# Pair masks, signs and layer norm moved within the turns of a two-layer graph kernel

### What does this kernel compute?

```python
# layer 0
h = jnp.maximum(_layernorm(x, axis=-1), 0.0)
x = x + (adj == 1).astype(x.dtype) @ h + h
# layer 1
h = jnp.maximum(_layernorm(x, axis=-1), 0.0)
wh = h @ weight_w
e = (wh @ a_src)[:, None] + (wh @ a_dst)[None, :]
e = jax.nn.leaky_relu(e, negative_slope=0.01)
scores = jnp.where(adj > 0, e, NEG_INF)
x = x + jax.nn.softmax(scores, axis=1) @ wh + bias
```

### What does the change do?

Each of the two pairs of a turn gets its own buffer for the edges (`pair_edges` becomes a list), and the low masks are written over the signs instead of into a buffer of their own. The row of s is loaded by one transfer of 256 KB from ScalarE's queue, a turn ahead, instead of two transfers of 128 KB from SyncE's queue ahead of the matrix. The signs of a turn's first pair are taken in steps 5 and 6 of the turn before (for the first of these turns in a piece ahead of it), those of the second pair in steps 0 and 1. The first pair is split in step 1 instead of 2 and multiplied in steps 2 and 3 instead of 3 and 4. In all turns the layer norm, the transposes, the projection and what hangs on them come one step later.

```diff
-        pair_edges, pair_low = unfilled(NS - 3), unfilled(NS - 2)
+        pair_edges = [unfilled(NS - 3), unfilled(NS - 2)]
...
-        SIGN_AT, SPREAD_AT, SPLIT_AT = ((0, 1), (2, 3)), (0, 4), (2, 5)
-        MULTIPLY_AT, COPY_AT = ((3, 4), (6, 7)), (4, 7)
+        SIGN_AT, SPREAD_AT, SPLIT_AT = ((5, 6), (0, 1)), (0, 4), (1, 5)
+        MULTIPLY_AT, COPY_AT = ((2, 3), (6, 7)), (3, 7)
...   SyncE
-                    if pairs:
-                        sup, j = pairs[0]
-                        sp.wait_ge(s_stored, pairs[-1][0] * 16 + 32)
-                        sp.wait_ge(pair_signs, done(sup * 2 + j))
-                    for n, (sup, j) in enumerate(pairs):
-                        sp.dma_start(pair_s[:, n, :], s_pairs[sup, j].broadcast_to([P, 2 * P])
-                                     ).then_inc(pair_s_in, 16)
...   VectorE
-                        elif r == 1:
+                        elif r == 2:
                             centre(turn - 1)
-                        elif r == 2:
+                        elif r == 3:
                             scale(turn - 1)
-                        elif r == 5:
+                        elif r == 6:
                             take_wh(turn - 1)
...
-                    dve.wait_ge(pair_done, done(sup * 2 + j))
+                    dve.wait_ge(pair_done, done(sup * 2 + j - 1))
...
-                    nc.vector.tensor_tensor(l16, e16, g16, ALU.bitwise_and).then_inc(pair_low_ready, 1)
-                    dve.wait_ge(pair_low_ready, done(u + 1))
-                    nc.vector.tensor_tensor(e16, e16, l16, ALU.bitwise_xor).then_inc(pair_masks, 1)
+                    nc.vector.tensor_tensor(g16, e16, g16, ALU.bitwise_and).then_inc(pair_low_ready, 1)
+                    dve.wait_ge(pair_low_ready, u + 1)
+                    nc.vector.tensor_tensor(e16, e16, g16, ALU.bitwise_xor).then_inc(pair_masks, 1)
...   TensorE
-                            for g, m in ((0, pair_edges), (1, pair_low)):
+                            for g, m in ((0, pair_edges[j]), (1, pair_sign[j])):
...
-                        elif r == 3:
+                        elif r == 4:
                             turn_h(turn - 1)
-                        elif r == 4:
+                        elif r == 5:
                             project(turn - 1)
...   ScalarE
-                        wait_apart(act, pair_low_ready, done(sup * 2 + j + 1 - 2))
+                        wait_apart(act, pair_done, done(sup * 2 + j - 1))
...
+                def load_pair_s(sup):
+
+                    act.wait_ge(s_stored, sup * 16 + 32)
+                    act.wait_ge(pair_signs, done(sup * 2))
+                    act.dma_start(pair_s.rearrange("p n i -> p (n i)"), s_sups[sup].broadcast_to([P, SUPW])
+                                  ).then_inc(pair_s_in, 16)
...
-                        elif r == 1:
+                        elif r == 2:
                             root(sup)
-                        elif r == 3:
+                        elif r == 4:
                             copy_turned(sup)
-                        elif r == 4:
+                        elif r == 5:
                             copy_s(sup)
-                        elif r == 5:
+                        elif r == 6:
                             take_exps(sup)
                         pair_steps(pairs, r)
+                        if pairs and r == 2:
+                            load_pair_s(pairs[0][0] + 1)
...
-                                sign_pair(pairs, n, half)
+                                sign_pair(sup + 1 - j, j, half)
...
+                def first_signs():
+                    for half in range(2):
+                        sign_pair(0, 0, half)
+
+                turns(act, body, early=first_signs, load=lambda: load_pair_s(0))
```

More of the change, by code:

```diff
@@ L186, in gnn_two_layers @@
         wh_sups = wh_dram.rearrange("s q (b d) -> s q b d", b=SUP)
-        s_pairs = s_dram.rearrange("a (s j i) -> s j a i", j=2, i=2 * P)
         s_sups = s_dram.rearrange("a (s i) -> s a i", i=SUPW)
@@ L237, in gnn_two_layers, with turns @@
         TURNS = T // NB
-        def turns(eng, body, between=None):
+        def turns(eng, body, between=None, early=None, load=None):
             body(0)
-            with eng.Fori(1, T0) as turn:
-                body(turn)
+            if load:
+                with eng.Fori(1, T0 - 1) as turn:
+                    body(turn)
+                load()
+                with eng.Fori(T0 - 1, T0) as turn:
+                    body(turn)
+            else:
+                with eng.Fori(1, T0) as turn:
+                    body(turn)
+            if early:
+                early()
             with eng.Fori(T0, T0 + NE) as turn:
@@ L399, in _ @@
             def _(dve):
-                for s in (clamped, unpacked, kept, centred, wh_copied, low_ready, masks_ready, pair_low_ready):
+                for s in (clamped, unpacked, kept, centred, wh_copied, low_ready, masks_ready):
                     dve.sem_inc(s, HEAD)
@@ L554, in body @@
                         count[0] = chain.n
-                e16 = pair_edges.rearrange("p t i -> p (t i)").bitcast(U16)
-                l16 = pair_low.rearrange("p t i -> p (t i)").bitcast(U16)
                 def spread_pair(sup, j):
-                    dve.wait_ge(pair_done, done(sup * 2 + j))
-                    e_view = e16.rearrange("p (t b m w) -> p t b m w", b=2, m=8, w=W1)
+                    dve.wait_ge(pair_done, done(sup * 2 + j - 1))
+                    e_view = pair_edges[j].rearrange("p t i -> p (t i)").bitcast(U16).rearrange(
+                        "p (t b m w) -> p t b m w", b=2, m=8, w=W1)
                     w_pair = words[:, sup, 0:CT, 2 * j:2 * j + 2, :].bitcast(U16)
@@ L566, in split_pair @@
                     u = sup * 2 + j
+                    e16 = pair_edges[j].rearrange("p t i -> p (t i)").bitcast(U16)
+                    g16 = pair_sign[j].rearrange("p t i -> p (t i)").bitcast(U16)
                     dve.wait_ge(pair_edges_ready, u + 1)
                     dve.wait_ge(pair_signs, done(u + 1))
-                    g16 = pair_sign[j].rearrange("p t i -> p (t i)").bitcast(U16)
-                    nc.vector.tensor_tensor(l16, e16, g16, ALU.bitwise_and).then_inc(pair_low_ready, 1)
-                    dve.wait_ge(pair_low_ready, done(u + 1))
-                    nc.vector.tensor_tensor(e16, e16, l16, ALU.bitwise_xor).then_inc(pair_masks, 1)
+                    nc.vector.tensor_tensor(g16, e16, g16, ALU.bitwise_and).then_inc(pair_low_ready, 1)
+                    dve.wait_ge(pair_low_ready, u + 1)
+                    nc.vector.tensor_tensor(e16, e16, g16, ALU.bitwise_xor).then_inc(pair_masks, 1)
                 def between():
                     dve.wait_ge(pair_done, done(2 * NE))
+                    dve.wait_ge(pair_signs, done(2 * NE + 1))
                 def take_turned_weights():
@@ L810, in take_exps, with sign_pair @@
                     act.dma_start(wh_sups[sup], wh[:, :, 0:D]).then_inc(wh_stored, 16)
[L812 to L816, removed]
+                def sign_pair(sup, j, half):
+                    if half == 0 and j == 0:
+                        wait_apart(act, pair_s_in, sup * 16 + 16)
                     if half == 0:
-                        wait_apart(act, pair_low_ready, done(sup * 2 + j + 1 - 2))
+                        wait_apart(act, pair_done, done(sup * 2 + j - 1))
                     for t in range(half * HC, (half + 1) * HC):
-                        last = nc.scalar.activation(pair_sign[j][:, t, :], pair_s[:, n, :],
+                        last = nc.scalar.activation(pair_sign[j][:, t, :], pair_s[:, j, :],
                                                     ACT.Sign, bias=d_col[:, t:t + 1])
@@ L882, in _ @@
                     norm_early(stage, k)
-                turns(act, body)
+                def first_signs():
+                    for half in range(2):
+                        sign_pair(0, 0, half)
+                turns(act, body, early=first_signs, load=lambda: load_pair_s(0))
                 store_x1(NS - 1)
@@ L972, in between @@
                 def between():
+                    pool.wait_ge(pair_s_in, NE * 16 + 16)
                     for s in pair_stored:
```

### What does the profiler show before the change?

One profiled execution on the slowest core, in us unless ns is written; L12 is line 12 of the kernel. 1 busy time (PEld: TensorE's weight loads), 2 busy tenths in 40 slices (PEclk: granted clock), 3 DMA queues, 4 the chain that ended last, 5 costly groups with the idle time before them and its releaser, 6 DMA issues. The chain is left out here.

```text
span 1455.1 us, 43250 instructions
## 1 busy us (share of the span) xinstructions
PE 1259.9 (87%) x16613; PEld 1215.1 (84%) x16613; DVE 1148.6 (79%) x2248; ACT 858.2 (59%) x1519; POOL 345.7 (24%) x469
## 2 busy tenths in 40 slices
PE   0677788698889889888878799999999998999997
PEld 0677777688879888877767789999999998998997
DVE  7888888888898888888788658888887676666664
ACT  3222222445553544552223888998999999898992
POOL 3224324332441443254324403111100000000000
PEclk9989999899999889999999999999999999999999
DMA  7799999898999999999998011111100000000000
GB/s 251 300 392 400 397 381 375 336 371 311 355 394 353 345 353 382 342 360 381 396 371 312 15 60 38 38 36 51 58 16 16 16 6 13 16 16 17 2 9 10
DMA packets 77458, 301.58 MB, mean 207 GB/s; under 512 B 31265, under 2 KB 39457, under 8 KB 44593
## 3 DMA queue, kind: packets, MB, share of 16 engines
q1 hardware_dynamic: 55456, 287.43, 51.6%
q10 hardware_dynamic: 21904, 12.77, 2.9%
HBM read 287.46 MB, written 12.71 MB: 206 GB/s over the span
## 5 line engine op out<-in xcount | busy, mean ns | idle before, releaser
L361 PE MATMUL psum<-gparts,arena 128*128 128x195 bf16 x7168 | 619.2, 248 | 15.8 <-issue 13.4
L361 PEld LDWEIGHTS psum<-gparts,arena 128*128 128x128 fp8e4 x7168 | 616.6, 98 | 18.2 <-issue 17.2
L310 ACT ACTIVATE arena<-arena,d_col 128x512 int8<-128x512 f32 x896 | 554.2, 709 | 54.7 <-DVE arena L342 51.0
L641 PE MATMUL psum<-arena 128*128 128x192 bf16 x4096 | 408.6, 265 | 27.9 <-DVE arena L459 23.6
L641 PEld LDWEIGHTS psum<-arena 128*128 128x128 fp8e4 x4096 | 375.8, 106 | 37.4 <-issue 29.9
L447 DVE TENSOR_SCALAR arena<-arena 128x2048 fp8e4<-128x2048 int32 x256 | 322.7, 1284 | 72.4 <-DMA arena<-adj 65.4
L627 PEld LDWEIGHTS psum<-pack,arena 128*128 128x128 fp8e4 x4096 | 115.5, 96 | 146.0 <-issue 145.0
L627 PE MATMUL psum<-pack,arena 128*128 128x16 bf16 x4096 | 121.9, 170 | 131.5 <-DVE arena L447 130.7
L772 ACT ACTIVATE arena<-psum 128x512 uint16<-128x512 f32 x128 | 76.0, 594 | 251.4 <-PE psum L627 249.6
L318 DVE TENSOR_SCALAR arena<-words 128x512 uint16 (+1 forms) x448 | 107.4, 312 | 98.0 <-PE psum L361 93.5
L342 DVE TENSOR_TENSOR arena<-arena 128x2048 uint16<-128x2048 uint16 x112 | 138.4, 1236 | 39.6 <-ACT arena L310 33.3
(11 more groups left out here) (107 smaller groups left out, 736.4 us busy)
## 6 DMA issues: line engine op xcount, KB each, us to landing
arena<-adj SPq DMA_DIRECT2D x256, 1024.0 KB, 8.4
partial_sums<-gparts ACTq DMA_DIRECT2D x16, 390.0 KB, 8.7
arena<-partial_sums SPq DMA_DIRECT2D x8, 780.0 KB, 4.7
arena<-s_row SPq DMA_DIRECT2D x16, 256.0 KB, 3.4
arena<-x ACTq DMA_DIRECT2D x16, 128.0 KB, 17.6
x_rows<-arena ACTq DMA_DIRECT2D x16, 128.0 KB, 11.8
wh_rows<-arena ACTq DMA_DIRECT2D x16, 128.0 KB, 11.7
gparts<-s_row SPq DMA_DIRECT2D x16, 128.0 KB, 4.4
```

Source lines behind the costliest of these rows:

```text
L310: last = nc.scalar.activation(sign[:, h % 2, k, :], s_rows[:, par, :], ACT.Sign, bias=d_col[:, t:t + 1])
L361: last = nc.tensor.matmul(psum[:, 4 * par + b, g * 3 * DE:(g + 1) * 3 * DE], m[:, slot, (h % 2) * HC + k, b * P:(b + 1) * P].bitcast(FP8), ...
L641: last = nc.tensor.matmul(psum[:, bank, 0:3 * D], m8[:, t, :], h_parts[:, tt, :, :].rearrange("p c d -> p (c d)"), start=(tt == 0), stop=( ...
```

### How fast was the old version?

| | us |
|---|---|
| median of three runs | 1453.6 (1451.34 to 1455.35) |
| profiled execution, its own time | 1456.85 |
| its span | 1455.1 |
| busy in the span: TensorE, VectorE, ScalarE, GpSimd | 1259.9, 1148.6, 858.2, 345.7 |
| signs of the pairs on ScalarE (line 820, two groups) | 52.7 and 52.6 |
| products of the pairs on TensorE (line 683) | 95.1 |

### What was expected?

No engine full in the eight turns with pairs: TensorE and VectorE hold each other up. Of 48 us gained, transfers leave 20; signs cost 3: 1453.6 - 20 + 3, about 1437 us, between 1421 and 1452.

### Faster or slower?

The kernel now needs 1.4% less time.

The kernel after takes 1431.33 us (median of four runs, 1428.90 to 1435.46), the kernel before 1454.16 us beside it, so the medians are 22.8 us apart. The ratio estimated from the runs is 0.9859 with a 95% interval of 0.9835 to 0.9884, which stands for 16.9 to 24.0 us: the gain is clear of the noise and under 2 per cent. The profiled spans are 1428.9 and 1455.1 us.

The account below looks back on a forecast made before the run.

Parts of the forecast that it names:

- the wait of 4.27 us: In a turn with pairs, TensorE waits for VectorE's clamp while VectorE has layer norm and two clamps; most should go.
- the slow matmuls behind it: TensorE's next 32 matmuls take 5.04 instead of 2.80 us; most of these 2.2 us should go.
- the change splits the masks before the layer norm: In turns with pairs, TensorE thereby gets a pair half to multiply while VectorE centres, removing most waiting and slow matmuls.
- The size before the transfers: Gain in the eight turns with pairs before any DMA limit: about 6 us a turn, 48 us in eight.
- The transfers take back half: At 388 GB/s a 50 us stretch's 18.4 MB needs 47 us; about 2.5 us a turn kept, 20 in all.
- The second buffer: Removes VectorE's 2.94 us wait for pair products before its second spread; only lets VectorE run ahead, as TensorE is busy.
- The first signs, 3 us: Ahead of the pairs, 16 signs on ScalarE of 0.49 us each hold up evacuations once, at most 8 us, likely 3.

### Why was the prediction right, and where it was not?

**The main cause.** In the eight turns of the first stage that carry pairs, the layer norm's first half, the centring, used to stand in a step that also ends with the keeping of words, in which VectorE packs a block's bits into `words`. In the turn shown VectorE then needed 7.0 us up to the next clamp, while TensorE had 2.80 us of matmuls; TensorE waited 4.27 us and ran its next 32 matmuls in 5.04 us instead of 2.80. One step later the centring stands away from the keeping. With the layer norm and what hangs on it one step later and nothing else changed, the kernel before went to 1434.05 us, a ratio of 0.9867 (0.9841 to 0.9892), against 0.9859 (0.9835 to 0.9884) for the whole change. Over the eight turns, 389.32 instead of 410.88 us, TensorE's waits for the clamp fell from 39.9 to 18.2 us, its whole idle time by 12.9 us and its busy time by 8.7 us. So the move is shown to be the cause. Its parts (centring, scaling, transposes, projection) moved together, and that it is the centring's distance from the keeping is read from the traces. The centring also came to the step of a pair's split, the making of the two masks, after which TensorE has products to multiply while VectorE clamps; which of the two counts was not parted.

**Direction and time: right.** 1437 us was forecast, between 1421 and 1452; measured 1431.33, with an interval wholly on the faster side. The place was right too: the eight turns with pairs became 25.7 us shorter, the rest of the span stayed.

**What makes it faster: half right.** The prediction took the wait of 4.27 us and the slow matmuls behind it as the cost to be removed, and that is so. But it credited "the change splits the masks before the layer norm and gives TensorE a pair half to multiply while VectorE centres". This step failed: neither the earlier split nor the earlier products are needed. With the first pair's split and products put back where they were and the layer norm left in its new step, the kernel took 1428.03 us (ratio 0.9814, 0.9761 to 0.9867), not slower than the whole change as far as the intervals tell. With the layer norm put back and the pairs left early it took 1442.84 us: keeping, centring and split then stand in one step, and TensorE waits up to 4.3 us for the split.

**The size before the transfers: too large.** "About 6 us a turn, 48 us in eight" was forecast; a turn fell by 3.2 us on average, and by 2.2 in the last six. The slow matmuls came near their price: 2.2 us a turn were forecast, and TensorE's busy time fell by 12.7 / 8 = 1.6. The wait was mis-sized: TensorE's idle time fell by 13.0 / 8 = 1.6 us a turn, not by about 4. The 4.27 us did not vanish but became several waits, of 0.4 to 2.4 us for the clamp, and one of 1.99 us is left in each of the eight turns; in all, TensorE's waits for the clamp fell from 39.9 to 23.1 us. A single wait read in one turn is not what its removal gives; the work that caused it is still done by the same engine.

**"The transfers take back half": not shown.** The prediction let the turns shrink only until the matrix comes in at the 388 GB/s of the turns without pairs, 47 instead of 50 us, which gave 20 us in all. That is close to what was measured, but the trace does not bear out the reason: VectorE's waits for the matrix fell from 21.3 to 3.1 us in the eight turns. The term itself was read from one stretch, at 367 GB/s; the eight turns together moved 356 GB/s, by which the same sum gives 410.88 x (1 - 356 / 388) = 33.9 us. The DMA engines are now 0.98 busy at 377 GB/s, so they may be near a limit, and VectorE, busy 352.96 of 385.21 us, may be too. The run that was to test the transfers, with an eighth of the matrix's bytes left out in these turns, came out slower (1512.75 us) because its transfers ran at 270 GB/s. Two errors of the sum, an idle time too large and a cut for the transfers that no wait shows, cancelled; that 1437 came so near 1431.33 is luck.

**The second buffer: nothing after the moves, open before them.** VectorE's wait before the spread was held to cost nothing, since TensorE is busy meanwhile. With one edge buffer for both pairs the kernel took 1428.93 us (0.9831, 0.9776 to 0.9885), but in the new order this wait does not come back, so the run does not price it. What bounds it is the kernel with all steps put back and the rest of the change left in: there the waits, 23.4 us before, are gone, and the gain is 7.0 us at 1446.57, which the signs and the row of s share. With the layer norm later and one buffer, as in the kernel before, the waits fell to 2.3 us by themselves.

**The first signs, 3 us: not found.** They were to hold up ScalarE's evacuations once. In the stretch of the trace that holds them (249.59 to 295.96 us) VectorE waited 0.4 us for an evacuation; no run leaves them out.

**The rest of the change.** With the layer norm and the pair steps both put back, the early signs, the row of s from ScalarE's queue and the buffers together gave 1446.57 us, 0.9955 (0.9930 to 0.9981). The three were not parted in that order of steps. One difference that the traces show is that SyncE's queue, which brings the matrix, waited 27.5 us for ScalarE's signs in these turns before, and no longer does. On top of the later layer norm the three, with the earlier pair steps, cannot be told from nothing: 0.9859 for all against 0.9867 for it alone.

**The clock.** TensorE's granted clock in these turns, a mean between its two levels of 1.2 and 2.4 GHz, rose from 0.91 to 0.97 of the upper one with the same instructions, and the 2048 matmuls of layer 0 in them fell from 203.9 to 189.9 us. The Trainium skill, in "TensorE: Matmul & The Clock Gate", Part 1, says that the clock is throttled by default and that activity releases it. The traces agree: in a row of matmuls without waits 32 of them took 2.80 us, and behind idle times of 4.27 and 4.28 us they took 5.04 and 5.28 us. A wait in between can go either way: behind the 1.99 us left in each of the eight turns the 32 matmuls took 4.1 to 4.5 us in six and 2.80 in two. So a long idle time at TensorE is often paid twice. That cutting one wait into pieces pays even where their sum does not fall is not shown: every kernel here with a higher clock than before also had less idle time.

### What carries over to other kernels?

Where two engines work in step, add up for each step what the slower one does between two results that the other waits for, and move side work (here a layer norm) out of a step that already has some. Where TensorE stands still for shorter times it can gain as much in clock as in idle time, here 12.7 us of busy time beside 13.0 of idle. The moved work should not land on the next such step: the scaling, also one step later, now stands beside a keeping, and 1.99 us of waiting are left there in each turn. When a change has several parts, run the cheapest alone: here a move by one step, without new buffers or queues, gave as much as the whole change, as far as the intervals tell.

### What did the hardware show that was not expected?

Transfers of 112 rows of 8 KB (896 KB) took a median of 13.3 us to land, those of 128 rows (1024 KB) 8.5 us in the same run; the turns with them moved 270 GB/s at a DMA share of 1.03, against 377 GB/s at 0.98 with full transfers. The Trainium skill, in "DMA: Bandwidth & Descriptors", section "Why a DMA increments its semaphore by 16 and not by 1", says that a transfer uses the largest number of engines up to 16 that divides the outer dimension of both its source and its destination. By that 112 rows would use all 16 as 128 do, so this rule does not account for the slower rate; no run here shows what does.
